# Block loads of x and the mix's weights, a last sum on 128 partitions with its scatter split over two engines, and coefficients taken together

### What does this kernel compute?

```python
# layer 0: spectral mix, then a blur over all four axes, then a mask of columns
x_ht = dht_2d(x)
out_ht[:, :, :20, :20] = compl_mul2d(x_ht[:, :, :20, :20], w1)
y = dht_2d(out_ht) / (H * W)
y = gaussian_smoothing_4d(y)          # radius 4, images and channels too
x = y * (abs(fftfreq(W)) <= 0.25)     # columns 33 to 95 are zero
# layer 1: residual block
out = conv3x3(bn0(x), w1); out = prelu(bn1(out), a1)
out = bn2(conv3x3(out, w2)) + x
out = prelu(out, a2)
```

### What was edited?

x and wmix are laid out in DRAM so that each transfer's 128 x 1280 floats are one block of 655,360 bytes. `pcol` and `prow` are loaded between x and f2tab. DVE computes the variances after its last copy of stage 1 and the refined root between the two cuts of mirrored sums; ACT takes its square root ahead of `hbuf`; `coefficients` stands ahead of all additions and works on three columns at a time: nine operations and a memset. The 14 idle products are gone. In the loop DVE writes `y3 = C2 * neg2 + y2` in one instruction on 128 partitions (`final_sum`), in place of neg2; then DVE copies the pieces of the upper half of rows to `obuf` and ACT, at the end of its step, those of the lower half. The last stores wait for one engine each. The diff, shortened:

```diff
--- before.py
+++ after.py
@@ -100,7 +100,7 @@
 SPARE_BANK = 7
-BUSY_ROWS, BUSY_TURNED, BUSY_MIXED = 3, 3, 14
+BUSY_ROWS, BUSY_TURNED = 3, 3
@@ -176,6 +176,7 @@
         neg2 = sb("neg2", [128, 2, 512])
+        y3 = neg2
@@ -247,12 +248,13 @@
         neg2_ready = sem("neg2_ready")
-        cols_out = sem("cols_out")
+        y3_ready = sem("y3_ready")
+        cols_out = [sem(f"cols_out_{e}") for e in ("act", "dve")]
...
-        S0, SH0, B1, B2, C1, C2 = (coef[:, i:i + 1] for i in range(6))
+        SH0, B1, B2, C1, C2, S0 = (coef[:, i:i + 1] for i in (1, 2, 3, 4, 5, 9))
@@ -280,6 +282,18 @@
+        def column_pieces(b, g, half):
+
+            e = 4 * g + 1
+            for e0, ne in [(e, 4)] if g != 4 else [(e, 1), (e + 2, 2)]:
+                w0 = 2 * e0 + 92 if e0 < EPAD else 2 * (e0 - EPAD - 1)
+                q = (e0 - e) * N
+                for par in range(2):
+                    src = y3[par * C:(par + 1) * C, (G * b + g) % 2, q:q + ne * N].rearrange(
+                        "p (e h) -> p e h", e=ne)[:, :, half * 64:half * 64 + 64]
+                    dst = obuf[half * C:(half + 1) * C, b, :, w0 + par:w0 + par + 2 * ne - 1:2]
+                    yield dst.rearrange("p h e -> p e h"), src
@@ -290,31 +304,30 @@
-                src = x[n] if n < NX else wmix[:, (n - NX) * XL:(n - NX + 1) * XL]
...
                         sp.wait_ge(x_lo_ready, XS * (n - XR) + h + 1)
-                    sp.dma_start(ring[:, n % XR, part], src[:, part]).then_inc(x_in[n % XR][h], 16)
+                    sp.dma_start(ring[:, n % XR, part], x[n, h] if n < NX else wmix[n - NX, h]).then_inc(x_in[n % XR][h], 16)
...
                 load(n)
+            for dst, src in ((pcol_sb[:, :], pcol), (prow_sb[:, :, :], prow)):
+                sp.dma_start(dst, src).then_inc(norm_in, 16)
...
                 load(n)
-                if n == NX + 1:
-                    for dst, src in ((pcol_sb[:, :], pcol), (prow_sb[:, :, :], prow)):
-                        sp.dma_start(dst, src).then_inc(norm_in, 16)
...
-            sp.wait_ge(cols_out, G)
+            for written in cols_out:
+                sp.wait_ge(written, G)
@@ -322,7 +335,7 @@
             sp.wait_ge(last_mid_ready, FILL)
-            sp.wait_ge(cols_out, G * B)
+            sp.wait_ge(cols_out[0], G * B)
@@ -443,6 +456,8 @@
             take_rows(NX - 1)
+            act.wait_ge(inv_ready, 1)
+            act.activation(root[:, :], inv[:, :], ACT.Sqrt).then_inc(root_ready, 1)
@@ -452,9 +467,6 @@
                 "p (i j) -> p i j", j=KE), ACT.Copy).then_inc(modes_out, 1)
-
-            act.wait_ge(inv_ready, 1)
-            act.activation(root[:, :], inv[:, :], ACT.Sqrt).then_inc(root_ready, 1)
@@ -534,13 +546,22 @@
                 if n >= 2:
-                    act.wait_ge(cols_out, n - 1)
+                    for written in cols_out:
+                        act.wait_ge(written, n - 1)
...
+            def columns(n):
+
+                act.wait_ge(y3_ready, n + 1)
+                for dst, src in column_pieces(n // G, n % G, 0):
+                    last = act.activation(dst, src, ACT.Copy)
+                last.then_inc(cols_out[0], 1)
...
-                act.wait_ge(cols_out, G)
+                for written in cols_out:
+                    act.wait_ge(written, G)
@@ -593,6 +614,8 @@
                     yt_split(b + 1, TURN_Y_AT[g])
+                if G * b + g > 0 and g >= 0:
+                    columns(G * b + g - 1)
@@ -619,8 +642,10 @@
             neg_sum(G * B - 1)
-
-            act.wait_ge(cols_out, G * B + 1)
+            columns(G * B - 1)
+
+            act.wait_ge(last_mid_ready, FILL)
+            act.wait_ge(cols_out[1], G * B)
@@ -653,22 +678,18 @@
                 dve.wait_ge(scale_ready, 1)
-                for l in range(3):
-                    g, be, m = (pcol_sb[:, 4 * l + i:4 * l + i + 1] for i in range(3))
-                    s = S0 if l == 0 else coef[:, 9 + l:10 + l]
-                    sh = (SH0, B1, B2)[l]
-                    link(dve.tensor_tensor(s, root[:, l:l + 1], g, ALU.mult))
-                    link(dve.tensor_tensor(coef[:, 13:14], m, s, ALU.mult))
-                    link(dve.tensor_tensor(sh, be, coef[:, 13:14], ALU.subtract))
-                for l in range(2):
-                    link(dve.tensor_scalar((C1, C2)[l], pcol_sb[:, 12 + l:13 + l], -1.0, 1.0, ALU.mult, ALU.add))
+                g, be, m = (pcol_sb[:, i:i + 9:4] for i in range(3))
+                link(dve.tensor_tensor(coef[:, 9:12], root[:, 0:3], g, ALU.mult))
+                link(dve.tensor_tensor(coef[:, 15:18], m, coef[:, 9:12], ALU.mult))
+                link(dve.tensor_tensor(coef[:, 1:4], be, coef[:, 15:18], ALU.subtract))
+                dve.tensor_scalar(coef[:, 4:6], pcol_sb[:, 12:14], -1.0, 1.0, ALU.mult, ALU.add)
...
                 for e0, e1 in ((0, E0), (E1, NE)):
-                    link(dve.tensor_scalar(u[:, e0:e1, 0], u[:, e0:e1, 0], SH0, None, ALU.add))
-                    link(dve.tensor_scalar(yr[:, e0:e1, 0], yr[:, e0:e1, 0], B2, None, ALU.add))
+                    dve.tensor_scalar(u[:, e0:e1, 0], u[:, e0:e1, 0], SH0, None, ALU.add)
+                    last = dve.tensor_scalar(yr[:, e0:e1, 0], yr[:, e0:e1, 0], B2, None, ALU.add)
+                last.then_inc(u_static, 1)
                 dve.memset(coef[:, 14:15], 0.0).then_inc(coef_ready, 1)
-                dve.memset(coef[:, 15:16], 0.0).then_inc(u_static, 1)
@@ -688,6 +709,7 @@
             take_turned(NX - 1)
+            variances()
@@ -697,6 +719,9 @@
                 last.then_inc(dve_sums, 1)
+                if cut == 0:
+                    refine_root()
+            coefficients()
@@ -735,12 +760,7 @@
-            variances()
-            add_mirrored(0)
-            refine_root()
-            add_mirrored(1)
-            coefficients()
-            for k in range(2, KH // 2):
+            for k in range(KH // 2):
@@ -810,31 +830,22 @@
                 if G * b + g >= 2:
-                    dve.wait_ge(cols_out, G * b + g - 1)
+                    dve.wait_ge(y3_ready, G * b + g - 1)
...
+            def final_sum(b, g):
+                n = G * b + g
+                dve.wait_ge(neg2_ready, n + 1)
+                dve.scalar_tensor_tensor(y3[:, n % 2], neg2[:, n % 2], C2, y2[:, n % 2], ALU.mult, ALU.add).then_inc(y3_ready, 1)
             def columns(b, g):
-                dve.wait_ge(neg2_ready, G * b + g + 1)
-                e = 4 * g + 1
-                runs = [(e, 4)] if g != 4 else [(e, 1), (e + 2, 2)]
-                for half in range(2):
-                    cols = slice(half * 64, half * 64 + 64)
-                    for e0, ne in runs:
-                        w0 = 2 * e0 + 92 if e0 < EPAD else 2 * (e0 - EPAD - 1)
-                        q = (e0 - e) * N
-                        for par in range(2):
-                            rows = slice(par * C, (par + 1) * C)
-                            sneg, spos = (v[rows, q:q + ne * N].rearrange("p (e h) -> p e h", e=ne)[:, :, cols]
-                                          for v in (neg2[:, (G * b + g) % 2], y2[:, (G * b + g) % 2]))
-                            dst = obuf[half * C:(half + 1) * C, b % 2, :, w0 + par:w0 + par + 2 * ne - 1:2]
-                            last = dve.scalar_tensor_tensor(dst.rearrange("p h e -> p e h"), sneg,
-                                                            C2[rows, :], spos, ALU.mult, ALU.add)
-                    if half == 0 and G * b + g == G * B - 1:
-
-                        last.then_inc(cols_out, 1)
-                last.then_inc(cols_out, 1)
+
+                dve.wait_ge(y3_ready, G * b + g + 1)
+                for dst, src in column_pieces(b, g, 1):
+                    last = dve.tensor_copy(dst, src)
+                last.then_inc(cols_out[1], 1)
@@ -851,6 +862,7 @@
                 if g > 0 and not at_end:
+                    final_sum(b, g - 1)
@@ -901,11 +914,13 @@
-                    dve.wait_ge(cols_out, G)
+                    for written in cols_out:
+                        dve.wait_ge(written, G)
...
                             [128, C // FILL, MID1 - MID0])).then_inc(mid_ready[1], 1)
+            final_sum(B - 1, G - 1)
@@ -984,7 +999,6 @@
-            keep_busy(BUSY_MIXED)
@@ -1269,7 +1283,8 @@
     w0 = a["L0_conv_w1"].reshape(C, C, KH, 2, KH, 2)
-    wmix = w0.transpose(3, 0, 2, 4, 5, 1)[:, :, MIX_ORDER].reshape(128, KH * KH * 128)
+    wmix = w0.transpose(3, 0, 2, 4, 5, 1)[:, :, MIX_ORDER].reshape(128, WCUT, XS, XL // XS)
+    wmix = wmix.transpose(1, 2, 0, 3)
@@ -1289,13 +1304,14 @@
     shared = {n: _np.ascontiguousarray(v) for n, v in shared.items()}
-    shapes = dict(x=(NX, 128, XC * BI * N), **{n: v.shape for n, v in shared.items()})
+    shapes = dict(x=(NX, XS, 128, XL // XS), **{n: v.shape for n, v in shared.items()})
...
         near = _np.clip(_np.arange(BI) + core * B - R, 0, IMAGES - 1)
-        x = a["x"][near].reshape(BI, NX, XC, N, N).transpose(1, 3, 0, 2, 4).reshape(shapes["x"])
```

(2 more changed lines are left out.)

### What did one profiled run look like?

The page is one execution under the profiler, slowest core; times in us unless marked ns, Lnnn a source line. Parts: engine busy times, 40 slices in busy tenths (PEclk is TensorE's granted clock), DMA queues, the critical chain, the costliest instruction groups (busy, mean ns, idle before and its releaser), DMA issues.

```text
span 366.3 us, 6896 instructions; the slowest of 8 cores (364.3 to 366.3 us)
## 1 busy us (share of the span) xinstructions
PE 302.4 (83%) x2336; PEld 288.5 (79%) x2336; DVE 282.1 (77%) x401; ACT 188.6 (51%) x275; POOL 108.5 (30%) x115
## 2 busy tenths in 40 slices
PE   0899899989999999999789999997879969678200
PEld 0899899989999898999688799897769968678200
DVE  0678788877888791588851699999998999998930
ACT  2667677676767670011075777664554655443200
POOL 7000000000000000438600567455463674654300
PEclk9999999999999999999899999999998978969855
DMA  7999999999999999910000000000000029200068
GB/s 194 333 338 329 338 341 327 317 338 325 344 343 331 320 338 319 330 66 0 2 2 1 2 0 2 3 1 0 2 0 2 3 57 314 90 0 3 0 187 271
DMA packets 13402, 59.64 MB, mean 163 GB/s; under 512 B 1724, under 2 KB 2488, under 8 KB 12344
## 3 DMA queue, kind: packets, MB, share of 16 engines
q1 hardware_dynamic: 13048, 57.10, 47.6%
q10 hardware_dynamic: 320, 2.10, 1.7%
HBM read 50.80 MB, written 8.39 MB: 162 GB/s over the span
## 4 chain that ended last, share of the span: by engine, by line
DVE 30%; DMA 28%; PE 17%; issue 13%; ACT 4%; POOL 2%; SPq 1%; DVEq 1%; ACTq 0%; POOLq 0%
DMA ring<-in_x_dram 28%; DVE obuf L832 8%; DVE v_lo L794 5%; PE bank L1059 4%; PE bank L965 3%; DVE y L814 2%; DVE x_lo L686 2%; DVE mixed L718 2%; ACT x_hi L442 2%; PE bank L945 2%; DVE act_f L783 2%; DVE v_lo L796 1%; PE bank L1003 1%; PE bank L1109 1%; PE bank L1027 1%
## 5 line engine op out<-in xcount | busy, mean ns | idle before, releaser
L686 DVE TENSOR_TENSOR x_lo<-ring,x_hi 128x1280 fp32r<-128x1280 f32 x64 | 94.4, 1487 | 16.5 <-ACT x_hi L442 15.8
L442 ACT ACTIVATE x_hi<-ring 128x1280 fp32r<-128x1280 f32 x64 | 81.6, 1276 | 40.1 <-DMA ring<-in_x_dram 39.7
L945 PE MATMUL bank<-x_hi,fwd_split 128*80 128x256 f32 x640 | 85.4, 285 | 16.1 <-ACT x_hi L442 15.8
L945 PEld LDWEIGHTS bank<-x_hi,fwd_split 128*80 128x80 f32 x640 | 77.6, 151 | 19.7 <-issue 19.5
L832 DVE SCALAR_TENSOR_TENSOR obuf<-neg,coef,y 64x256 f32<-64x256 f32 (+2 forms) x80 | 63.8, 798 | 1.0
L1109 PE MATMUL bank<-v_hi,w_hi 128*128 128x256 f32 x144 | 44.3, 307 | 12.7 <-DVE v_lo L796 9.1
L951 PE MATMUL bank<-x_lo,fwd_split 128*80 128x256 f32 x320 | 44.4, 285 | 0.0
L275 POOL TENSOR_TENSOR xx<-hbuf 64x40 f32<-64x40 f32 (+1 forms) x8 | 2.5, 310 | 141.6 <-ACT hbuf L450 138.5
L1109 PE MATMUL bank<-v_lo,w_hi 128*128 128x256 f32 x144 | 41.8, 290 | 0.0
L1109 PE MATMUL bank<-v_hi,w_lo 128*128 128x256 f32 x144 | 41.7, 290 | 0.0
L1109 PEld LDWEIGHTS bank<-v_hi,w_hi 128*128 128x128 f32 x144 | 28.8, 200 | 14.3 <-issue 14.1
(11 more groups left out here) (121 smaller groups left out, 504.9 us busy)
## 6 DMA issues: line engine op xcount, KB each, us to landing
ring<-in_x_dram SPq DMA_DIRECT2D x64, 640.0 KB, 16.8
ring<-in_wmix_dram SPq DMA_DIRECT2D x10, 640.0 KB, 18.6
out_dram<-obuf SPq DMA_DIRECT2D x12, 512.0 KB, 6.2
out_dram<-obuf ACTq DMA_DIRECT2D x4, 512.0 KB, 10.4
...
```

Of the source, the lines that this page charges most:

```text
L442: act.activation(x_hi[:, n % 2, part], ring[:, n % XR, part], ACT.Copy).then_inc(x_hi_ready, 1)
L686: dve.tensor_tensor(x_lo[:, n % 2, part], ring[:, n % XR, part], x_hi[:, n % 2, part].bitcast(F32), ALU.subtract).then_inc(x_lo_ready, 1)
L945: pe.matmul(full, fwd_split[:, t, i * NF:i * NF + BF], x_hi[:, n % 2, i * XW:(i + 1) * XW], start=i + t == 0, stop=False)
```

### How fast was the old version?

| | |
|---|---|
| device time, median of 3 runs | 367.96 us (367.92 to 368.95) |
| device time of the profiled execution | 367.96 us |
| its span, slowest core (core 3) | 366.3 us |
| spans of the eight cores | 364.3 to 366.3 us |
| busy: PE / DVE / ACT / POOL | 302.4 / 282.1 / 188.6 / 108.5 us |
| HBM read / written | 50.80 / 8.39 MB |

### Did it help?

Faster: a run takes 3.0% less time than it did.

The changed kernel takes 357.67 us (median of four runs, 357.52 to 358.01) against 368.45 for the kernel before in the same comparison (367.92 to 371.05). The ratio is 0.9697, with a 95% interval of 0.9676 to 0.9717. The two profiled executions have spans of 366.3 us (core 3) and 356.0 us (core 2): 10.3 us less, where the forecast's sum was 16.7. The changed time is 0.3 us inside the upper end of the wide range (346 to 358) and 3.2 us outside the forecast's own (348.5 to 354.5).

What follows compares the result with a forecast made beforehand. The prediction took DMA and PE as near their limits in the x stage and DVE as the loop's bound, PE close behind in image 0. Its terms summed to -16.7 us, from 367.96 to 351.3; own range 348.5 to 354.5, wide 346 to 358.

Steps and rivals of the forecast that it cites:

- POOL in the way: Rival, loop: DVE's wide sum and copies all slowed beside POOL, 3.2 us a group, 358.4 us in all; chance 0.17.
- x, -1.0: x stage: loads in blocks run slightly faster, as row distance costs a little; -1.0 us, bounds -3.1 and +2.2.
- Between the stages, -5.3: Mode sums to inverse: idle products gone, coefficients ahead of the additions, inverse begins near 178.1; -5.3 us, bounds -5.8 and -3.5.
- Group cost on DVE, 2.4 us: Loop: sum 0.90, two copies 1.25, plus 0.25 for POOL, in place of 3.55 us a group; bounds 1.6 and 3.2.
- two elements a cycle: Rival, loop: DVE's strided copies take 0.35 us each, a group 1.6, total 348.1 us; chance 0.17.
- Image 0, -6.7: Loop, eight steps of image 0: DVE falls to 53.7 us, PE sets the end at 58.7; -6.7 us.
- the pieces wait for nothing and m12 has a step's time: Loop before the last steps: ACT's copies, 1.3 us for two, do not wait, and the m12 queued behind them is not late.
- Image 1, -4.6: Loop, first four steps of image 1: DVE still sets the time and saves 1.15 us a group; -4.6 us.
- Step 4 to 5, +1.0: Step ahead of the last three: m12 comes behind hi and ACT's pieces, 4.5 us against 3.49; +1.0 us.
- the last three, +2.2: Last three steps: a chain sum2, final_sum, ACT's pieces, m12, POOL's pq takes 5.0 us a step against 4.27; +2.2 us.
- the slower rival: Rival: ACT's pieces become the bound at 1.9 us each, about +4.7 us, 372.7 in all; chance 0.03.
- The end, -2.3: After the last sum: both halves' stores start together, over about 18.2 us after the sum against 20.0; -2.3 us.

Runs made afterwards that it cites:

- a_blocks: The kernel before with only the new DRAM layout of x and the mix's weights, one block per transfer; ratio 1.0025 to the kernel before.
- k_layout: The kernel of e_late with x and the mix's weights back in the old layout; ratio 0.9441 to the kernel before.
- i_small: The kernel of e_late with each queue's last stores cut as 4, 12, 16, 16 and 16 rows, not 16 four times; ratio 0.9431 to the kernel before.
- b_coefs: The kernel before with coefficients computed together, variances and root earlier, small parameters loaded first, no idle products after the mix; ratio 0.9843 to the kernel before.
- h_sum_first: The changed kernel with DVE's final sum ahead of its prelu, except in the last steps; ratio 0.9617 to the kernel before.
- e_late: The changed kernel with ACT's copies of a group one step later, ahead of its negative part; 348.49 us, ratio 0.9436 to the kernel before.
- f_sp_late: The kernel before with SP's four last stores waiting until both halves of the last columns are written; ratio 1.0042 to the kernel before.
- g_one_queue: The changed kernel with all eight last stores on SP's queue, the two halves in turn; ratio 0.9693 to the kernel before.

### Why was the prediction right and where it was not?

The direction and the main mechanism held: DVE set the loop, its work per group fell, and PE became the next limit. The change gained 10.8 us by the medians and 10.3 between the profiles; 16.7 were forecast. The time is in the wide range only by its edge, and nearest to the rival with POOL in the way (358.4), of which one half was seen: the sum is slowed beside POOL, the copies little. But that rival too had -2.3 for the end, so its nearness is chance. The range holds by its width and not by the sum. By the forecast's own terms:

- **x, -1.0: wrong.** +0.3 in the profile, and a_blocks and k_layout show no gain. The one row that was read as a cost of distance, 329 against 335 GB/s, was a difference between the two stretches. They differ with blocks as well: over the eight cores of i_small 330 to 335 in the first and 327 to 332 in the second, of k_layout, with the old layout, 332 to 337 and 326 to 330.
- **Between the stages, -5.3: right, for a partly different reason.** -5.5 on the profiled core (-5.1 on the mean of the eight), and b_coefs shows it alone. The wait ahead of the last passes came as forecast, 1.70 us for 1.8, and the inverse starts at 178.35 for 178.1. The nine operations were put at 4.9 us by the old rate and took 1.5. The old rate was not that of small operations. The timelines of DVE and of POOL in the kernel before, side by side:

```profile
165.08 0.16 DVE L662 TENSOR_TENSOR coef<-pcol_sb,coef 128x1 f32<-128x1 f32 x1
165.34 1.59 DVE L660 TENSOR_TENSOR coef<-root,pcol_sb 128x1 f32<-128x1 f32 x1
...
167.71 1.59 DVE L660 TENSOR_TENSOR coef<-root,pcol_sb 128x1 f32<-128x1 f32 x1
```

```profile
165.10 1.81 POOL L397 TENSOR_TENSOR w_lo<-w_f,w_hi 128x768 fp32r<-128x768 f32 x1
...
167.47 1.82 POOL L385 TENSOR_TENSOR w_f<-w_f,prow_sb 128x768 f32<-128x768 f32 x1
```

A multiplication of one column takes 0.16 us, or 1.59 when POOL is in an operation of 1.8 us, and it then ends within 0.02 us of POOL's end. The additions into `mixed`, which read one operand from a bank of PSUM, take 2.48 us for twelve beside the same POOL work and 2.32 ahead of it. In the changed kernel the coefficients are ahead of POOL's work on the weights, which begins at 161.25. So a good part of the 9.3 us was waiting for POOL, and the new order takes it away along with seven operations; no run parts the two. The Trainium skill, SBUF — State Buffer, section "SBUF: two separate sides", has this as a rule: a vector operation with two SBUF inputs and a GpSimd operation that reads SBUF lock one pair of ports for a whole instruction. These rows agree, 1.59 against 0.16. It bears on the scatter too, below.
- **Group cost on DVE, 2.4 us: right in sum, wrong in its parts.** 1.30 for the sum and 1.04 for the copies. The sum was put at 0.90 and takes 1.54 beside POOL's `v_f` and 0.75 where POOL is idle; a copy was put at 0.6 and takes 0.39 undisturbed. Two rivals each held halfway: two elements a cycle for the copies, POOL in the way for the sum. h_sum_first shows that the disturbance moves with the order.
- **Image 0, -6.7: -5.4 on the profiled core.** The 58.7 us forecast for the eight steps are the 58.5 of the four cores whose clock stays at 1.00; the 60.0 of the others is the clock, and a fall to half clock in image 0 was one of the prediction's signs of being wrong. The step that failed is "the pieces wait for nothing and m12 has a step's time". The final sum is late on DVE, ACT waits up to 2.48 us for it, `u_hi`, `z` and `m` wait with it, and PE waits 2.54 us for `z` ahead of the fall. e_late takes the wait away, and the eight steps come to 57.4, with PE as the limit: from 65.4 that is -8.0 (from the 64.3 of the cores without a fall, -6.9).
- **The step ahead of the eight, no term: -1.0.** The forecast left it out, though a group's cost falls there too.
- **Image 1, -4.6: -3.7.** DVE is busy 28.2 of the 29.2 us, so it sets these steps as forecast. Its group cost was mis-sized for them: by form in this stretch a group takes 1.43 for the sum and two copies of 0.60, 2.64 us and not 2.4.
- **Step 4 to 5, +1.0, and the last three, +2.2: +0.6 and +2.5.** (The four terms for the first add to 4.4, not to 4.5, as those of the slower rival add to +4.4, not +4.7; neither changes the reading.) The chain through ACT's pieces was forecast at 5.0 us a step and is 5.1; e_late confirms it by breaking it.
- **The end, -2.3: wrong, +1.9 (+0.9 on the mean of the cores).** The columns' part held, 4.8 us against 4.75. The step that failed is "both halves start together", with 4.19 MB at 374 GB/s from the start. It rested on 205 GB/s as the rate of one half and 365 as that of both; but at the same distance from the first issue f_sp_late has 205 to 238 with both halves issued. From the first issue to the end are 17.0 us, not 13.5, and over the cores 15.8 to 17.1, against 16.1 to 17.0 before. So the stores take as long from their first issue as they did, and their later start (4.8 us after the sum, not 3.95) is paid. Before the change SP's half used the slow first microseconds while the scatter still ran, so making it wait costs its 1.3 us in full (f_sp_late). The number of queues is not the cause (g_one_queue); the size of the first transfers has a part in it (i_small). That the first transfers are carried out one after another, or that any series starts slowly, both fit these runs; which it is stays open.

The section of the Trainium skill's SBUF — State Buffer that the prediction weighed has two such transfers serialize, for a gain of 6%. "The trace disagrees: 365 against 205" does not stand: in the changed kernel 201 and 352 GB/s follow each other with both halves issued throughout, and the 19.3 us that were worked out for the stores started from the same 205. No run here has one half alone behind its first microseconds, so the 6% is neither shown nor refuted.
